# The first group's router product turned on TensorE in two batches, with its matrices on 32x64 array tiles

**Profiler page.** How to read it: one execution, slowest core, us unless ns; L and a number is a source line. 1 busy time by engine, 2 the same in 40 slices (tenths; PEclk the granted TensorE clock), 3 DMA queues, 4 the chain that set the end, 5 groups by cost and what they waited for, 6 DMA issues and landing times.

```text
span 234.2 us, 8045 instructions
## 1 busy us (share of the span) xinstructions
PE 218.1 (93%) x3524; PEld 118.8 (51%) x3524; DVE 151.3 (65%) x431; ACT 116.0 (50%) x127; POOL 33.7 (14%) x34
## 2 busy tenths in 40 slices
PE   3999769789999999999989999999999999999991
PEld 2656537654565466546535546546554745434330
DVE  3594588998973987288936895489629850680002
ACT  3457053044357344654327524743564417667662
POOL 2023024024000420024002400041002402000000
PEclk9999999999999999999999999999999999999999
DMA  6999999307997999898996999799976314475877
GB/s 127 366 416 410 340 364 409 129 3 247 359 340 283 353 394 326 308 336 319 344 348 227 369 383 363 283 346 367 372 288 240 150 62 179 183 318 224 332 288 279
DMA packets 20779, 68.92 MB, mean 294 GB/s; under 512 B 3526, under 2 KB 3912, under 8 KB 20744
## 3 DMA queue, kind: packets, MB, share of 16 engines
q1 hardware_dynamic: 20448, 68.33, 78.8%
q10 hardware_dynamic: 296, 0.07, 0.2%
HBM read 34.84 MB, written 33.55 MB: 292 GB/s over the span
## 4 chain that ended last, share of the span: by engine, by line
PE 83%; DMA 5%; ACT 3%; DVE 3%; issue 2%; SPq 1%; ACTq 1%; POOL 1%; DVEq 0%
PE out_ps L533 35%; PE p_ps L483 24%; PE p_ps L533 5%; DMA x_sb<-in_x_dram 3%; PE p_ps L508 3%; PE p_ps L493 3%; PE p_ps L550 3%; PE p_ps L499 3%; PE out_ps L535 2%; DVE xT_sb L363 2%; PE out_ps L561 2%; DMA scores<-in_L_cond_b_dram 1%; ACT zp_sb L236 1%; ACT out_sb L263 1%; PE out_ps L593 1%
## 5 line engine op out<-in xcount | busy, mean ns | idle before, releaser
L539 PE MATMUL out_ps<-x_sb,aT_own 64*64 64x512 f32 x228 | 105.6, 595 | 0.0
L533 PE MATMUL out_ps<-x_sb,aT_own 64*64 64x512 f32 x228 | 105.4, 594 | 0.0
L363 DVE STREAM_TRANSPOSE xT_sb<-x_sb 128x1024 f32<-128x1024 f32 x64 | 74.5, 1216 | 37.3 <-DMA x_sb<-in_x_dram 32.0
L535 PE MATMUL out_ps<-experts_sb,sT_sb 64*64 64x512 f32 x192 | 88.9, 597 | 0.0
L537 PE MATMUL out_ps<-experts_sb,sT_sb 64*64 64x512 f32 x192 | 88.9, 597 | 0.0
L263 ACT ACTIVATE out_sb<-out_ps,out_bias,w_sum 128x1024 f32<-128x1024 f32 (+1 forms) x57 | 65.8, 1191 | 40.9 <-PE out_ps L539 37.6
L483 PE MATMUL p_ps<-xT_sb,rT 32*64 32x256 f32 x2048 | 60.4, 377 | 3.8 <-issue 3.5
L483 PEld LDWEIGHTS p_ps<-xT_sb,rT 32*64 32x64 f32 x2048 | 47.1, 131 | 21.3 <-issue 15.7
L533 PEld LDWEIGHTS out_ps<-x_sb,aT_own 64*64 64x64 f32 x228 | 27.8, 133 | 55.0 <-issue 41.3
L226 POOL TENSOR_TENSOR z_halves<-z_halves 128x512 f32<-128x512 f32 x8 | 10.2, 1275 | 122.3 <-ACT z_halves L244 122.3
L539 PEld LDWEIGHTS out_ps<-x_sb,aT_own 64*64 64x64 f32 x228 | 27.7, 133 | 0.0
(11 more groups left out here) (101 smaller groups left out, 247.1 us busy)
## 6 DMA issues: line engine op xcount, KB each, us to landing
x_sb<-in_x_dram SPq DMA_DIRECT2D x64, 512.0 KB, 6.8
out_dram<-out_sb SPq DMA_DIRECT2D x62, 512.0 KB, 4.3
out_dram<-out_sb SPq DMA_DIRECT2D x4, 256.0 KB, 2.8
experts_sb<-n_L_ffn_expert_bias_dram SPq DMA_DIRECT2D x2, 256.0 KB, 16.6
out_sb<-L_ffn_router_weight_dram SPq DMA_DIRECT2D x1, 256.0 KB, 4.2
out_sb<-in_L_cond_weight_dram SPq DMA_DIRECT2D x2, 128.0 KB
out_sb<-in_cond_dram SPq DMA_DIRECT2D x1, 64.0 KB, 1.8
out_sb<-in_L_cond_W_dram SPq DMA_DIRECT2D x1, 64.0 KB
```

Source lines behind the costliest of these rows:

```text
L363: last = nc.vector.transpose(xT_sb[:, half, :, t:t + 2, :].rearrange("p c t r -> p t c r"), x_sb[:, j % SLOTS:j % SLOTS + 2, H // 2 * half ...
L533: nc.tensor.matmul(into[low, to_a], aT_own[low, own, :], x_sb[low, s, to_a], start=first, stop=last)
L535: nc.tensor.matmul(into[low, to_b], sT[high, own_high, low], experts_sb[high, to_b], start=first, stop=last)
L539: done = nc.tensor.matmul(into[high, to_b], aT_own[high, own, :], x_sb[high, s, to_b], start=first, stop=last)
```

**Timings so far.**

| what | value |
|---|---|
| median of three runs | 239.65 us |
| profiled execution, its time | 236.05 us |
| its span | 234.2 us |
| TensorE matmuls busy | 218.1 us, 93% |
| VectorE busy | 151.3 us, 65% |
| ScalarE busy | 116.0 us, 50% |
| HBM traffic | 68.4 MB, 292 GB/s over the span |

**Reference program.**

```python
# x (128, 64, 1024) f32, cond_128 (128, 128)
h = gelu(embedding @ W0 + b0, approximate=False)
h = gelu(h @ W1 + b1, approximate=False)
att = softmax(h @ W2 + b2)                                # (128, 8)
agg_w = einsum('bk,koi->boi', att, weight[..., 0])        # a 64x64 matrix per sample
agg_b = att @ bias_k
flat = (einsum('boi,bih->boh', agg_w, x) + agg_b[:, :, None]).reshape(8192, 1024)
scores = softmax(flat @ router_weight.T + router_bias)    # 64 experts
topk_w, topk_idx = top_k(scores, 8)
w_sum = topk_w.sum(-1, keepdims=True)
w_dense = zeros.at[arange(T)[:, None], topk_idx].add(topk_w)
out = x + (flat * w_sum + w_dense @ expert_bias)
```

**Change tried.** The eight tiles of the first group are transposed whole on TensorE (eight 128x128 transposes per tile), copied out by VectorE (first half) and ScalarE (second half), and multiplied with the whole router on 128 rows by 64 columns of the array. They form two units of four tiles, each with a softmax of its own. The sample matrices are made on 32x64 array tiles from a weight matrix that is loaded once, without zero blocks; the early part covers 8 tiles. The router's four copies are written by sixteen DMAs from SBUF to SBUF and first used by the second group. x's first two tiles are loaded ahead of the mixing weights. The output products of the first group start before the second group's router product; groups 1 and 2 have an order of their own, and from group 3 on the loop is as before.

The diff's core (programs of the DMA queue, ScalarE, VectorE and TensorE, in this order):

```diff
+OS = 4
+GS = C // (OS * NQ)
 SLOTS = 26
-EARLY = 2 * GT
+EARLY = GT
+HG = GT // 2
+UNITS = [(0, HG), (HG, HG)] + [(GT * g, GT) for g in range(1, NG)]
...
-            for p in range(PAIR):
-                rows = slice(C * p, C * p + C)
-                sp.dma_start(w_rows[rows, :, p, :], w_koi.rearrange("k (s g) i -> (k s) g i", g=GS)).then_inc(mats_loaded, 16)
-                sp.dma_start(bias_rows[rows, p, :],
-                               bias_k.unsqueeze(1).to_broadcast([K, OS, C])).then_inc(mats_loaded, 16)
-            for j in range(2 * GT):
+            for j in range(PAIR):
+                load_x(j)
+            for q in range(NQ):
+                sp.dma_start(w_rows[Q * q:Q * q + Q].rearrange("p f i -> p (f i)"),
+                             w_koi.rearrange("k (s q f) i -> q (k s) (f i)", s=OS, q=NQ)[q]).then_inc(mats_loaded, 16)
+            sp.dma_start(bias_rows, bias_k.unsqueeze(1).to_broadcast([K, OS, C])).then_inc(mats_loaded, 16)
+            for j in range(PAIR, GT + PAIR):
                 load_x(j)
             for p in range(PAIR):
                 sp.dma_start(experts_sb[C * p:C * p + C, :], expert_bias).then_inc(experts_loaded, 16)
+            for j in range(GT + PAIR, 2 * GT):
+                load_x(j)
+            sp.wait_ge(rT_kept, 1)
+            for b in range(NQ):
+                for q in range(NQ):
+                    sp.dma_start(rT4[Q * q:Q * q + Q, b].rearrange("p c e -> p (c e)"),
+                                 rT_sb[Q * b:Q * b + Q].rearrange("p c e -> p (c e)")).then_inc(rT4_loaded, 16)
             for j in range(2 * GT, SLOTS):
                 load_x(j)
...
+            keep_first(0)
+            keep_first(1)
+            keep_early(0)
+            keep_early(1)
+            nc.scalar.activation(row_terms[:].rearrange("p (f e) -> p f e", e=NE), terms_ps, ACT.Copy).then_inc(small_kept, 1)
+            keep_first(2)
+            keep_first(3)
+            keep_first(4)
+            keep_first_zp(0)
+            keep_first(5)
+            keep_first_z(0)
+            keep_first(6)
+            keep_first(7)
             exponentials(0)
...
+            keep_first_zp(1)
+            keep_late(0, 0)
+            keep_first_z(1)
+            keep_late(0, 1)
+            keep_first_sT(0)
+            exponentials(1)
+            keep_late(1, 0)
+            keep_late(1, 1)
+            keep_pair(0, 0)
+            keep_first_sT(1)
+            keep_pair(0, 1)
+            keep_pair(0, 2)
+            keep_zp(1)
+            keep_z(1)
+            keep_pair(0, 3)
+            exponentials(2)
+            keep_zp(2)
+            keep_z(2)
+            keep_sT(1, 0)
+            keep_sT(1, 1)
+            keep_pair(1, 0)
+            keep_pair(1, 1)
...
-            for pair in range(GT // 2):
-                turn_pair(0, 0, pair)
-                turn_pair(0, 1, pair)
-            turn(1, 0)
-            turn(1, 1)
+            keep_first(0)
+            dve.wait_ge(net_pe, 5)
+            dve.wait_ge(dve_consts, 2)
+            nc.vector.tensor_tensor(att_diag, attT_ps.rearrange("r (j a) -> r a j", a=PAIR).unsqueeze(2).to_broadcast([P, PAIR, OS, NJ]),
+                                    own_slice[:].unsqueeze(1).unsqueeze(3).to_broadcast([P, PAIR, OS, NJ]), ALU.mult).then_inc(diag_ready, 1)
+            for j in range(1, GT - 1):
+                keep_first(j)
             dve.wait_ge(early_kept, HH)
             dve.wait_ge(small_kept, 1)
 
-            for g in range(NG):
-                n, start = GT, FIRST[g]
+            for u, (start, n) in enumerate(UNITS):
                 kept = shares[:, 1:n + 1]
+                logits = first_logit_ps[u] if u < 2 else logit_ps
...
+                for g in (1, 2) if u == 1 else (u + 1,) if 2 <= u < NG - 1 else ():
+                    turn(g, 0)
+                    turn(g, 1)
...
+            def turn_first(j):
+                pe.wait_ge(x_loaded[j], 16)
+                if j == 1:
+                    pe.wait_ge(rT_kept, 1)
+                for half in range(2):
+                    if j >= 2:
+                        pe.wait_ge(first_kept[half], j - 1)
+                    for c in range(HC // 2):
+                        at = P * (HC // 2 * half + c)
+                        last = nc.tensor.transpose(first_bank(j, half)[:, P * c:P * c + P], x_sb[:, j, at:at + P], ident[:])
+                    last.then_inc(first_done, 1)
+
+            def make_first_zp(b):
+                for half in range(2):
+                    pe.wait_ge(first_kept[half], HG * (b + 1))
+                for c in range(HC):
+                    for s in range(2):
+                        last = nc.tensor.matmul(first_zp_ps[b][NE * s:NE * s + NE, :], rT_sb[:, c, :],
+                                                first_xT[b][:, c, PAIR * s:PAIR * (s + 1), :].rearrange("p t n -> p (t n)"),
+                                                start=(c == 0), stop=(c == HC - 1))
+                last.then_inc(zp_done, 1)
+
+            def make_first_z(b):
...
+            def make_early():
+                for f in range(GS):
+                    for q in range(NQ):
+                        for p in range(PAIR):
+                            last = nc.tensor.matmul(out_ps[q // 2][C * p:C * p + C, BANK * (q % 2) + P * f:BANK * (q % 2) + P * f + OS * EARLY],
+                                                    w_rows[Q * q:Q * q + Q, f, :], att_diag[Q * q:Q * q + Q, p, :, 0:EARLY],
+                                                    start=True, stop=True, tile_position=(Q * q, C * p))
+                last.then_inc(early_done, 1)
+
+            def make_late(w):
+                if w == 1:
+                    pe.wait_ge(late_kept, 2)
+                for h in range(2):
+                    for q in range(NQ):
+                        for p in range(PAIR):
+                            at = BANK * q + BANK // 2 * h
+                            last = nc.tensor.matmul(p_ps[C * p:C * p + C, at:at + OS * (NJ - EARLY)],
+                                                    w_rows[Q * q:Q * q + Q, 2 * h + w, :], att_diag[Q * q:Q * q + Q, p, :, EARLY:NJ],
+                                                    start=True, stop=True, tile_position=(Q * q, C * p))
+                last.then_inc(late_done, 1)
...
-            def make_rT4(half):
-                for b in (2 * half, 2 * half + 1):
-                    last = nc.tensor.matmul(p_ps[:, BANK * b:BANK * (b + 1)], select[:, b].rearrange("p q r -> p (q r)"),
-                                            rT_sb.rearrange("p c e -> p (c e)"), start=True, stop=True)
...
-                nc.tensor.matmul(late_ps[s % 4][:, 0:OS * (NJ - EARLY)], w_rows[:, s, :, :].rearrange("p a i -> p (a i)"),
-                                 att_diag[:, :, EARLY:NJ], start=True, stop=True).then_inc(late_done, 1)
...
-            make_rT4(0)
+            pe.wait_ge(r_total_ready, 1)
+            nc.tensor.matmul(terms_ps[:, 0], r_total[:].to_broadcast([NE, P]), ident[0:NE, 0:NE], start=True, stop=True)
+            pe.wait_ge(rb_loaded, 16)
+            nc.tensor.matmul(terms_ps[:, 1], ones[0:1, :], rb_row, start=True, stop=True)
+            turn_first(0)
             pe.wait_ge(net_dve, 6)
...
-            make_rT4(1)
-            pe.wait_ge(zeros_set, 1)
-            pe.wait_ge(mats_loaded, 16 * 2 * PAIR)
-            pe.wait_ge(early_diag, 1)
-            for s in range(GS):
-                last = nc.tensor.matmul(out_ps[1][:, P * s:P * s + P], w_rows[:, s, :, :].rearrange("p a i -> p (a i)"),
-                                        att_diag[:, :, 0:EARLY], start=True, stop=True)
-                if (s + 1) % (GS // HH) == 0:
-                    last.then_inc(early_done, 1)
...
+            turn_first(1)
+            pe.wait_ge(mats_loaded, 16 * (NQ + 1))
+            pe.wait_ge(diag_ready, 1)
+            for p in range(PAIR):
+                nc.tensor.matmul(terms_ps[C * p:C * p + C, 2], bias_rows, att_diag[0:Q, p, 0, :], start=True, stop=True, tile_position=(0, C * p))
+            make_early()
+            turn_first(2)
+            turn_first(3)
+            turn_first(4)
+            pe.wait_ge(early_kept, HH)
+            pe.wait_ge(small_kept, 1)
+            make_first_zp(0)
+            turn_first(5)
+            make_first_z(0)
+            turn_first(6)
+            make_logits(0)
+            turn_first(7)
+            make_first_zp(1)
             make_late(0)
-            pe.wait_ge(rb_loaded, 16)
-            nc.tensor.matmul(terms_ps[:, NE:2 * NE], ones[0:1, :], rb_row, start=True, stop=True)
-            nc.tensor.matmul(terms_ps[:, 2 * NE:], rows_b, att_diag[:, 0, :], start=True, stop=True)
-            pe.wait_ge(r_total_ready, 1)
-            nc.tensor.matmul(terms_ps[:, 0:NE], r_total[:].to_broadcast([NE, P]), ident[0:NE, 0:NE], start=True, stop=True).then_inc(small_done, 1)
-            for s in range(1, 4):
-                make_late(s)
-            pe.wait_ge(rT4_kept, 2)
-            make_half(0, 0)
```

(191 more changed lines are left out.)

115 lines of the change are left out of this document (42 added, 73 removed).

**Predicted.** TensorE, busy 93% of the span, was taken as the bound: 2.5 us of work saved plus 5.5 us idle time minus 4 us new waits, about 4 us, 3.5 counted. Predicted 236.0 us, 8 in 10 between 232.5 and 240.0.

**Effect.** Run time went up by 2.6%.

The kernel takes 242.61 us after the change (median of 6 runs, 241.13 to 243.17), where the kernel before takes 239.71 us (6 runs). The ratio is 1.026, with a 95% interval of 1.0217 to 1.0304: the kernel became slower. A later pairing of the same two kernels, with nine runs of the kernel before, gave 1.0224 (1.0171 to 1.0277).

A forecast was written before the change was run, and what follows sets the result against it.

The forecast's parts named there:

- forecast sum: Whole kernel: 2.5 us of work saved plus 5.5 us idle time gone minus 4 us new waits, about 4 us, 3.5 counted.
- TensorE sets the end, whatever happens to the other engines: Whole span: TensorE, busy 93%, bounds the kernel; only work removed before and just behind 49.52 us counts.
- The first output product begins near 35 us: Start-up: two half batches let the first output begin near 35 us, with the second group's work still to do.
- TensorE saves 2.5 us of work: TensorE's start-up: about 20.2 us of router replication, mixing and 32-row products removed, about 17.8 us added.
- added terms: TensorE's start-up: 64 x transposes 8.4 us, 64 first-group zp matmuls 7.5 us, 64 short late products 1.9 us.
- Most of some 5.5 us of idle time around the first softmax goes: Around the first softmax (36.50 to past 44.69 us): most of TensorE's some 5.5 us idle time disappears.
- New waits of about 4 us behind it: Behind that idle time: group 2's zp and z copies without output products, about 3 us; back-to-back output pairs, about 1 us.
- The strongest way to the other side: the two column halves do not overlap, 243.5 us: First group's 128-row zp matmuls: no overlap adds 7.5 us, about 243.5 us; slower by over 1% had 0.18.

**Why the prediction was wrong.**

The prediction was 236.0 us, faster, and the kernel became slower by 2.6% (ratio 1.026, interval 1.0217 to 1.0304). The main cause is the order of TensorE's program behind the first output product. The output products of group 0 are spent back to back ahead of group 1's router product and beside its copies, and none is left to run while group 2's product (zp) and its transpose (z) are copied: TensorE idles 8.24 us from the first output product (35.54 us) to group 3's router product (88.00 us, from where its program is the same as before), where the kernel before idled not at all between the same two points. Moving four of these output tiles into the gaps, with nothing else changed, cut this idle time to 5.96 us and brought the ratio to 1.0051 (0.9993 to 1.0108), where the unaltered change had 1.026 and, in a later pairing, 1.0224. Keeping the changed head and putting the order of before behind the first output pair cut it to 5.07 us and brought the ratio to 0.9962 (0.9911 to 1.0013).

The forecast sum was 4 us earlier; at group 3's product the changed kernel was 5.85 us late. Of the 9.9 us between the two, 4.2 are the new waits, 3.4 the saving of work that did not come, and 2.2 idle time ahead of the first output that stayed. So the waits are the largest miss but not the only one: with them at the forecast 4 us the kernel would still have been 1.6 us late there.

Step by step:

- *TensorE sets the end, whatever happens to the other engines.* The first half is right, the second not: 6.3 of the 8.24 us behind the first output are waits for ScalarE, GpSimd and VectorE. TensorE is busy for 91% of the span after, 93% before, and the lateness at group 3's product, 5.85 us, is in the end still: the last copy starts 7.45 us later (236.83 against 229.38 us).
- *The first output product begins near 35 us.* Right: 35.54 us, from 49.52 us. The two half batches do what they are for.
- *TensorE saves 2.5 us of work* (by its own terms 2.4). Wrong. Of the added terms the transposes took 9.4 us (8.4 forecast) and the small-tile late products 2.8 us (1.9); the zp products took 7.3 us (7.5). That leaves 0.7 us of the saving, and by busy time there is none: up to group 3's product it rose from 72.61 to 73.51 us. Most of the rest stands on a line that the sum held constant: the same 48 output products on each tile of the array took 23.2 us up to that point, where they had taken 22.0. The transposes are dearest at the start: the first tile's eight took 1.90 us, a later tile's 1.02 us. The late products were mis-sized by the clock: their second wave fell into a stretch in which 0.50 was granted, and took 1.9 us where the first took 1.0; in the profile of the kernel with the four moved output tiles, where the granted clock stayed at 1.00, both took 2.0 us.
- *Most of some 5.5 us of idle time around the first softmax goes.* Half right: all idle time ahead of the first output product fell by 3.3 us, from 9.54 to 6.25 us, and around the first softmax 3.0 of 5.7 us are left. New waits stand there: 1.2 us for VectorE's copy of the last turned tile, and 1.7 us for the second batch's z, whose copy on ScalarE stands behind a 1.66 us copy of late matrices.
- *New waits of about 4 us behind it.* This is the term that failed most: 8.24 us. The copies of zp and z account for 3.4 us (2.8 of them group 2's, forecast 3); output pairs back to back cost 1.9 us, forecast 1; VectorE's step between the logits of one group and the next router product costs 1.0 us, which was left out, as were the 2.0 us without a cause in the profile. The kernel before has such causeless time too, but ahead of its first output product (2.2 us).
- *The strongest way to the other side: the two column halves do not overlap, 243.5 us.* The time came out there, for another reason. The halves do overlap: the 64 matmul instructions were busy for 7.3 us in all, 114 ns each, where the prediction reckoned 7.5 us side by side and twice that one after the other. The Trainium skill, "TensorEngine Tiling (Array Packing)", section Tiling Modes, says that different tiles execute in parallel; the trace agrees.

Two other causes fall. ScalarE's late copies: without half of them the changed kernel had a ratio of 1.0183 (1.0137 to 1.0228) beside 1.0224 (1.0171 to 1.0277) with all, and group 3's product started at the same time (88.03 against 88.00 us). They are long: all late copies took 6.1 us before (48 tiles of x) and 6.7 us after (56), while TensorE's products for them fell from 6.3 to 2.8 us. The Trainium skill, "TensorEngine Tiling (Array Packing)", section Performance Considerations, says that tiling speeds up TensorE but not the copies out of PSUM; these rows agree. And TensorE's clock: it was granted at 1.00 (2.4 GHz) up to 33 us, at 0.50, the lower of its two levels (1.2 GHz), from 34 to 36 us, behind idle stretches of 1.2 and 1.7 us, and at 1.00 again from 37 us; the first output product took 1.11 us, later ones 0.59. But in the profile of the kernel with the four moved output tiles the clock stayed at 1.00 throughout these stretches, its first output product began no earlier (35.66 us), and its busy time up to group 3's product was the same (73.47 against 73.51 us); and the one run of the changed kernel with a granted clock of 1.000 took 241.68 us, within the 241.13 to 243.17 us of the others.

What stays open: from group 3's product on, the programs of TensorE are the same, and yet the stretch to the last copy took 147.23 us before, 148.83 and 146.23 us in two profiles of the changed kernel, and 145.32 and 145.68 us in those with the other orders. Some of that is time without a cause in the profile, which comes and goes between runs. It was not pursued, and the 7 us between the two spans first compared contain 1.6 us of it. The gain of the moved output tiles is blurred by it too: they brought group 3's product 2.2 or 3.4 us forward, and the whole span 5.7 or 4.3 us, against the two profiles of the changed kernel. Nor did any order tried here make the changed head a measurable gain: at 0.9962 the interval includes 1, and at group 3's product that kernel is still 1.6 us behind the kernel before.

**What to carry to other kernels.**

An earlier first output is not a gain by itself: where an engine works through a fixed program, each piece of independent work is also filler for a later wait, and a piece that is done early is missing there. When a change reorders a start-up, lay the new order out stage by stage and ask for every copy between two dependent products which product runs meanwhile; if none is left, its full length counts, here 8.24 us of new idle time against 3.3 us won. Then hold work back for these places rather than spend it as soon as it is ready: moving four output tiles was worth 1.7% by the two ratios, and 2.2 to 3.4 us at the point from which the programs are the same.

**What the runs showed of the hardware.**

In the changed kernel sixteen DMAs of 64 KB that write the router's copies from SBUF to SBUF kept SyncE's queue issuing for 11.47 us, and landed in a median of 11.8 us; x's next tiles were issued only behind them:

```profile
14.24 11.47 SPq L203 DMA_DIRECT2D rT<-out_sb  x16
...
25.76 7.85 SPq L183 DMA_DIRECT2D x_sb<-in_x_dram  x10
```

In the kernel that kept the changed head but had the order of before behind the first output pair, an x tile that was issued at 13.96 us, ahead of these copies, landed 21.29 us later, and VectorE waited for it:

```profile
13.96 21.29 DMA x_sb<-in_x_dram
```

That the copies caused this was not tried. In the changed kernel no engine waits for an x tile between 35 and 90 us, so there they cost nothing that its trace shows.
